# An attention and routing pipeline: a tile's projection, picks and ranks on VectorE in three successive steps in place of two, and a new order of PE's and ScalarE's steps

## The chip, the cores and the metric

The kernel runs on one core of a Trainium2 chip. The metric is the device time of one execution in microseconds. PE is TensorE, DVE is VectorE, ACT is ScalarE, POOL is GpSimd, SP is SyncE, which issues most of the DMAs.

## The reference

```python
# x (32, 100, 256), ctx_768 (32, 361, 192); after it: 31 experts of 256, top 3
x = x + _L0_xattn_ref(_layernorm(x), ctx_768, ...)   # cross attention, one head of 256
x = x + _L0_ffn_ref(_layernorm(x), ...)              # mixture of experts

# _L0_ffn_ref
shared = _gelu(x @ ws1 + bs1) @ ws2 + bs2
aff = jax.nn.softmax(x @ Wr + br, axis=-1)
vals, idx = jax.lax.top_k(aff, K)                    # K = 3 of 31
# each expert: h = _gelu(x @ W1 + B1);  acc + g * (h @ W2 + B2), g the kept affinities
return shared + routed + x
```

## The kernel before

There are two units of work: 32 batches of 100 query tokens, and 25 tiles of 128 tokens (3,200 tokens in all). `starts(i)` is the tile that begins in batch `i`, `ends(i)` the tile whose last token lies in batch `i`, or None; seven of the 32 batches have no start, seven no end, so some steps lack a tile at a stage. `ended(i)` counts the tiles that end by batch `i`.

The first part is a software pipeline. Each engine has its own `step(i)` function and runs it for `i` in `STEPS` (line 291), -2 to 35, in the order written, with semaphores between engines. In step `i`:

- DVE (line 717) takes statistics of the context batch `i+2` (`new`), normalises batch `i+1` (`met`) and x, takes the row maximum of the scores of batch `i-1` (`rated`, line 782), and works on tiles: `mixed = ends(i-2)` (residual, logit parts and residual statistics, lines 807 to 843), `routed = ends(i-3)` (logits `rec`, maximum, normalised row `h`, indices, picks, mask, then `slotf`, `slotp` and `slot`, which need the rank), `gated = ends(i-4)` (gates).
- POOL (line 516) turns variances into 1/sqrt for the context (`rs`, lines 521 and 523) and for the residual (`rrs`, lines 542 and 544, `ends(i-2)`), adds up the masks (`msum`, line 537), and scatters the rows of tile `ends(i-3)` to the experts' lists with three indirect DMAs (line 552), in this order.
- ACT (line 603) copies transposes from PSUM, takes the exponentials of scores (line 638) and logits (line 659).
- PE (line 1065) transposes probabilities of batch `i-2` (line 1076), x (line 1023) and context (lines 1033, 1034), makes scores of batch `i-1`, mixes batch `i-2` with its probabilities (lines 1101, 1104), makes q, the output product `attn` of tile `ends(i-2)` (lines 1125, 1126), transposes `h` of tile `ends(i-3)` (line 1134) and makes its rank (lines 1141, 1142). `rank_ps` and `probs_ps` lie in one PSUM bank, so line 1072 lets the probability transposes wait for `slot_sum`.
- SP (line 356) loads context and x four steps ahead, one expert's weights a step, and sends a tile's residual and `h` rows out (`ends(i-4)`).

`resid`, `h_sb` and `slot` have four buffers, most other tiles of the pipeline two. After the pipeline PE counts the tokens of each expert (line 1206), DVE makes a table of 105 expert tiles, SP loads them by the table, and PE runs them (lines 1233, 1244, 1255); eight of the shared expert's products fill PE in between. The first ones are placed inside the steps: PE's `up_shared(0, 0)`, `up_shared(1, 1)` and `early(0)` behind step 33 (line 1196), `early(1)` behind step 34; DVE's `evac_shared(0)` and `(1)` behind steps 34 and 35 (line 911).

Of the kernel before, what the change touches and what calls it, by code (L numbers as in the profile page):

```python
# [118 lines left out]
def batch(i):  # L119
    return i if 0 <= i < B else None  # L120
# [7 lines left out]
def program(nc, x, ctx_t, cols, rows, wqt, wkt, wvt, wo, bo, w1, be1, w2, b2, wr, br, out):  # L128
# [8 lines left out]
    with stack:  # L137
# [153 lines left out]
        STEPS = range(-2, B + 4)  # L291
# [40 lines left out]
        def _(sp):  # L332
# [23 lines left out]
            def step(i):  # L356
# [24 lines left out]
                t = ends(i - 4)  # L381
# [90 lines left out]
        def _(pool):  # L472
# [43 lines left out]
            def step(i):  # L516
                b = batch(i + 2)
# [12 lines left out]
                t = ends(i - 3)  # L530
# [7 lines left out]
                t = ends(i - 2)  # L538
                if t is not None:
                    s = t % 2  # L540
                    pool.wait_ge(resid_stats, t + 1)
                    pool.tensor_tensor(rrs[s][:, 0:1], rmv[s][:, 1:2], eps_cols[:, 0:1], ALU.add).then_inc(resid_var, 1)
                    pool.wait_ge(resid_var, t + 1)
                    pool.tensor_tensor(rrs[s][:, 1:2], rrs[s][:, 0:1], mhalf[:, 0:1], ALU.pow).then_inc(resid_rstd, 1)  # L544
                t = ends(i - 3)
# [38 lines left out]
        def _(act):  # L584
# [18 lines left out]
            def step(i):  # L603
                b = batch(i - 2)
                if b is not None:
                    s = b % 2
                    act.wait_ge(probs_transposed, b + 1)
                    if b >= 2:
                        act.wait_ge(mix_made, b - 1)
                    act.activation(probs_t[s][:, 0:2, :], probs_ps[:, 0:2 * LQ].rearrange("p (t q) -> p t q", q=LQ), ACT.Copy)  # L610
                    act.activation(probs_t[s][0:KT[2], 2, :], probs_ps[0:KT[2], 2 * LQ:3 * LQ],  # L611
                                   ACT.Copy).then_inc(probs_t_copied, 1)
# [15 lines left out]
                if b is not None:  # L628
                    act.wait_ge(mix_made, b + 1)
                    act.activation(tok[:, 0, of_batch(b)], mix_ps[:, 0:LQ], ACT.Copy)  # L630
                    act.activation(tok[0:D2C, 1, of_batch(b)], mix_ps[0:D2C, LQ:2 * LQ], ACT.Copy).then_inc(mix_copied, 1)
                b = batch(i - 1)
                if b is not None:
                    s = b % 2
                    act.wait_ge(rowmax_made, b + 1)
                    if b >= 2:
                        act.wait_ge(probs_transposed, b - 1)
# [6 lines left out]
                if t is not None:  # L644
                    if t == 0:
                        act.wait_ge(qs_ready, 1)
# [683 lines left out]
```

## Time and profile before

| | us |
|---|---|
| median of 3 runs (506.53 to 510.08) | 507.89 |
| the profiled execution | 506.73 |
| its span, first to last instruction | 505.1 |
| PE busy in the span | 460.1 |
| DVE busy in the span | 359.1 |
| POOL busy in the span | 324.6 |

Busy times come from the profiler's records of that one execution. Issue of DMAs, waits and register work do not count as busy. In a row of a timeline the first number is the start in microseconds from the span's start, the second the duration, then engine, line and operation, what is written and read, and in brackets the idle time before it and what ended it.

### The profile page before, as it was taken

To read this page: it belongs to the slowest core of one execution; us is meant where nothing else is said; L and a number is where in the kernel's file an instruction comes from. 1 tells how busy PE (TensorE), PEld (TensorE's weight loads), DVE (VectorE), ACT (ScalarE), POOL (GpSimd) and SP (SyncE) were. 2 spreads that over 40 slices of the span, in tenths; PEclk is the share of its full clock that TensorE was granted. 3 is DMA by queue.
4 is the path that set the end of the run, shared out by engine and by line. 5 is a ranking of instruction groups with operands and counts; after the bars stand their busy time and mean duration, and the time that the engine had idled before them with its cause. 6 is when DMAs were issued, how large, how long until landed. Compare 5 with 4: busy or idle time off the path is not lost.

```text
span 505.1 us, 13609 instructions
## 1 busy us (share of the span) xinstructions
PE 460.1 (91%) x3168; PEld 400.1 (79%) x3168; DVE 359.1 (71%) x1614; ACT 246.2 (49%) x823; POOL 324.6 (64%) x382
## 2 busy tenths in 40 slices
PE   8798888889888898888999999999999999999992
PEld 8586766677676677667899888899999999999991
DVE  4949799797989889577366666676666766662784
ACT  1454655555564655555445445455555545543220
POOL 3325858585885858565088788888888888784000
PEclk9999999999999999999999999999999999999997
DMA  7554767767674983568289999998888889885999
GB/s 237 162 175 147 250 190 232 251 196 244 188 242 125 356 290 105 197 196 317 76 176 186 181 180 176 192 139 143 136 136 142 135 133 147 127 127 75 355 348 316
DMA packets 81152, 97.55 MB, mean 193 GB/s; under 512 B 9201, under 2 KB 65906, under 8 KB 81074
## 3 DMA queue, kind: packets, MB, share of 16 engines
q1 hardware_dynamic: 60786, 70.79, 46.3%
q0 software_dynamic: 19248, 25.40, 30.4%
q10 hardware_dynamic: 1040, 0.48, 0.6%
q8 instruction: 29, 0.48, 0.4%
q14 instruction: 49, 0.40, 0.2%
HBM read 54.91 MB, written 41.73 MB: 191 GB/s over the span
## 4 chain that ended last, share of the span: by engine, by line
PE 52%; DVE 14%; POOL 12%; DMA 5%; issue 5%; SPq 5%; ACT 1%; POOLq 0%; DVEq 0%; ACTq 0%
PE bank L1244 17%; PE bank L1255 16%; POOL expert_rows_in L552 6%; PE bank L1233 4%; DMA xt<-expert_rows_in 3%; DVE w_all L760 2%; POOL rrs L544 2%; POOL rs L523 2%; PE bank L1101 2%; DMA w_all<-sum 2%; PE bank L1089 1%; PE bank L1090 1%; SPq L465 1%; SPq L464 1%; PE bank L1104 1%
## 5 line engine op out<-in xcount | busy, mean ns | idle before, releaser
L574 POOL DMA_INDIRECT sum<-y_sb,token x105 | 167.4, 1594 | 52.6 <-issue 24.3
L672 ACT ACTIVATE up<-bank,b_all 128x128 f32<-128x128 f32 x260 | 81.3, 364 | 99.0 <-PE bank L1244 64.9
L1244 PE MATMUL bank<-xtt,w1b 128*128 128x128 f32 x840 | 111.2, 275 | 0.3 <-ACT xtt L698 0.3
L1255 PE MATMUL bank<-w_all,up 128*128 x420 | 108.7, 381 | 0.0
L1244 PEld LDWEIGHTS bank<-xtt,w1b 128*128 128x128 f32 x840 | 102.1, 192 | 0.7 <-ACT xtt L698 0.5
L967 DVE TENSOR_SCALAR y_sb<-bank,gate,inverse 128x256 f32<-128x256 f32 x105 | 57.1, 544 | 56.8 <-PE bank L1255 56.3
L552 POOL DMA_INDIRECT expert_rows_in<-xt,slot x75 | 79.1, 1055 | 21.2 <-issue 21.2
L1255 PEld LDWEIGHTS bank<-w_all,up 128*128 128x128 f32 x420 | 71.7, 191 | 5.8 <-issue 0.2
L698 ACT ACTIVATE xtt<-bank 128x256 f32<-128x256 f32 x105 | 40.2, 384 | 40.8 <-PE bank L1233 39.9
L959 DVE COPY w1b<-w_all 128x512 f32 x105 | 47.7, 454 | 17.0 <-PE bank L1244 5.1
L1233 PE MATMUL bank<-ident,xt 128*128 128x128 f32 x210 | 40.2, 274 | 1.4 <-DMA xt<-expert_rows_in 1.4
L1233 PEld LDWEIGHTS bank<-ident,xt 128*128 128x128 f32 x210 | 29.1, 141 | 13.2 <-DMA xt<-expert_rows_in 3.2
L638 ACT ACTIVATE w_all<-bank,negmax 100x361 f32<-100x361 f32 x32 | 18.0, 561 | 34.6 <-DVE negmax L782 34.6
L521 POOL TENSOR_TENSOR rs<-mv,eps_cols 128x4 f32<-128x4 f32 x32 | 6.7, 209 | 43.7 <-DVE mv L797 43.2
L523 POOL TENSOR_TENSOR rs<-rs,mhalf 128x4 f32<-128x4 f32 x32 | 33.1, 1033 | 2.5
L1101 PEld LDWEIGHTS bank<-w_all 128*128 128x128 f32 (+1 forms) x192 | 26.5, 191 | 9.1 <-ACT w_all L611 1.1
L760 DVE TENSOR_SCALAR w_all<-w_all,mv,rs 128x192 f32<-128x192 f32 x96 | 31.9, 387 | 0.3
L630 ACT ACTIVATE tok<-bank 128x100 f32<-128x100 f32 x32 | 8.1, 254 | 49.1 <-PE bank L1104 49.1
L724 DVE BATCH_NORM_STATS2 c<-w_all 128x6 f32<-128x192 f32 x96 | 27.4, 341 | 0.0
L1101 PE MATMUL bank<-w_all 128*128 128x100 f32 (+1 forms) x192 | 26.0, 271 | 0.9 <-ACT w_all L611 0.9
L1151 PEld LDWEIGHTS bank<-tok,w_all 128*128 128x128 f32 x200 | 25.7, 191 | 1.0
L1151 PE MATMUL bank<-tok,w_all 128*128 128x128 f32 x200 | 26.5, 276 | 0.0
(198 smaller groups left out, 918.2 us busy)
## 6 DMA issues: line engine op xcount, KB each, us to landing
xt<-expert_rows_in SPq DMA_DIRECT2D x105, 132.0 KB
w_all<-in_w SPq DMA_DIRECT2D x47, 256.0 KB, 4.5
w_all<-in_ctx SPq DMA_DIRECT2D x32, 288.0 KB, 3.1
w_all<-sum SPq DMA_DIRECT2D x15, 384.0 KB, 6.8
sum<-pad_rows SPq DMA_DIRECT2D x1, 3328.0 KB, 13.7
w_all<-in_x SPq DMA_DIRECT2D x25, 128.0 KB, 3.6
sum<-y_sb SPq DMA_DIRECT2D x25, 128.0 KB, 4.0
sum<-xt SPq DMA_DIRECT2D x25, 128.0 KB, 4.4
```

What stands on the lines that cost most here:

```text
L523: pool.tensor_tensor(rs[s][:, 1, :], rs[s][:, 0, :], mhalf[:, :], ALU.pow).then_inc(ctx_rstd, 1)
L552: pool.indirect_dma_start(xs, bass.IndirectOffsetOnAxis(ap=slot[s4][:, k:k + 1], axis=0), h_sb[s4][:, :], None).then_inc(scattered[s4], 16)
L574: pool.indirect_dma_start(sums[s], bass.IndirectOffsetOnAxis(ap=token[sx][:, 0:1], axis=0), y_sb[sx][:, :], None, compute_op=ALU.add).then ...
L672: ins = act.activation(up[s][:, m * P:m * P + P], up_ps[s][:, m * P:m * P + P], ACT.Gelu, bias=b1_all[:, e, m:m + 1].rearrange("p o n -> p ...
L760: ins = dve.tensor_scalar(z[s4][:, k, 0:D2], c_sb[s4][:, k, :], mv[s][:, k, 0:1], rs[s][:, 1, k:k + 1], ALU.subtract, ALU.mult)
L959: dve.tensor_copy(w1b[n.slot(2)][:, :], w1_all[:, bass.ds(e, 1), :].rearrange("p o n -> p (o n)"))\
L967: dve.tensor_scalar(y_sb[sx][:, :], down_ps[s], gate[s][:, 0:1], inverse[s][:, 0:1], ALU.mult, ALU.mult).then_inc(y_made, 1)
L1101: pe.matmul(mix_ps[:, 0:LQ], z[s4][0:KT[k], k, 0:P], probs_t[s][0:KT[k], k, :], start=(k == 0), stop=(k == 2))
L1151: mm = pe.matmul(up_ps[s][:, m * P:m * P + P], w1_all[:, NE, c * INTER + m * P:c * INTER + m * P + P], tok[:, c, cut(t)], start=(c == 0), ...
L1233: mm = pe.transpose(tile_ps[s][:, c * P:c * P + P], xt[sx][:, c * P:c * P + P], ident[:, :])
L1244: mm = pe.matmul(up_ps[s][:, m * P:m * P + P], w[:, c * INTER + m * P:c * INTER + m * P + P], xtt[s][:, c * P:c * P + P], start=(c == 0), ...
L1255: mm = pe.matmul(down_ps[s], up[s][:, m * P:m * P + P], w, start=(m == 0), stop=(m == 1))
```

## The change

A tile's work on DVE is spread over three steps: `mixed = ends(i-3)`, `routed = ends(i-4)` and `ranked = ends(i-5)` (rank, slots and gates). The instructions of the three are interleaved anew, the projection first, the row maximum ahead of the context normalisation. `STEPS` has one step more. POOL's `rrs` moves to the front of its step, for `ends(i-3)`; `msum` is for `ends(i-4)`, the scatters for `ends(i-5)`. PE's step begins with the x and context transposes; rank stands behind the mix and, like `h`, belongs to `ends(i-5)`. ACT copies x and context, then the probabilities, and takes the scores' exponential ahead of the mix copies. The core of the diff:

```diff
-        STEPS = range(-2, B + 4)
+        STEPS = range(-2, B + 5)
@@ SP, step
-                t = ends(i - 4)
+                t = ends(i - 5)
                 if t is not None:
                     sp.wait_ge(h_made, t + 1)
@@ POOL, step: rrs first
             def step(i):
+                t = ends(i - 3)
+                if t is not None:
+                    s = t % 2
+                    pool.wait_ge(resid_stats, t + 1)
+                    pool.tensor_tensor(rrs[s][:, 0:1], rmv[s][:, 1:2], eps_cols[:, 0:1], ALU.add).then_inc(resid_var, 1)
+                    pool.wait_ge(resid_var, t + 1)
+                    pool.tensor_tensor(rrs[s][:, 1:2], rrs[s][:, 0:1], mhalf[:, 0:1], ALU.pow).then_inc(resid_rstd, 1)
                 b = batch(i + 2)
...
-                t = ends(i - 3)
+                t = ends(i - 4)
                 if t is not None and t < TILES - 1:
...
-                t = ends(i - 2)
-                if t is not None:
...
-                t = ends(i - 3)
+                t = ends(i - 5)
                 if t is not None:
                     s4 = t % SLOTS
                     pool.wait_ge(slots_made, t + 1)
@@ DVE, step
-                mixed, routed, gated = ends(i - 2), ends(i - 3), ends(i - 4)
+                mixed, routed, ranked = ends(i - 3), ends(i - 4), ends(i - 5)
@@ PE, step
             def step(i):
+                if i > 0 and starts(i) is not None:
+                    turn_x(starts(i))
+                if i > 0 and batch(i) is not None:
+                    turn_ctx(i)
                 b = batch(i - 2)
...
-                    if ended(i - 4) > 0:
-                        pe.wait_ge(slot_sum, ended(i - 4))
+                    if ended(i - 6) > 0:
+                        pe.wait_ge(slot_sum, ended(i - 6))
...
-                if i > 0 and starts(i) is not None:
-                    turn_x(starts(i))
-                if i > 0 and batch(i) is not None:
-                    turn_ctx(i)
...
+                t = ends(i - 5)
+                if t is not None:
+                    s = t % 2
+                    pe.wait_ge(mask_made, t + 1)
+                    if t >= 1:
+                        pe.wait_ge(msum_made, t)
+                        pe.wait_ge(slot_sum, t)
+                    pe.matmul(rank_ps, tri[:, :], mask[s][:, :], start=True, stop=False)
+                    pe.matmul(rank_ps, ones[:, :], msum[s][:, :], start=False, stop=True).then_inc(rank_made, 1)
...
-                t = ends(i - 3)
+                t = ends(i - 5)
                 if t is not None:
                     pe.wait_ge(h_made, t + 1)
```

The order of DVE's step, before and after (m, r, k, g: an instruction of the mixed, routed, ranked, gated tile):

```
before: statistics of new x3 | g rsum | r rec | g gates | r max | r h | normalise met x3 | r indices |
        normalise x | r who | statistics of new x | row maximum | r picks | aggregate new | r mask |
        m rinv, x_part | r slotf | m resid, logit_part | r slotp | m statistics | r slot | m aggregate
after:  statistics of new x3 | m rinv, x_part | r rec | m resid, logit_part | r max | m statistics |
        row maximum | m aggregate | r indices | normalise met x3 | r who | k slotf | normalise x | r picks |
        k slotp | statistics of new x | r mask | k slot | aggregate new | k rsum | r h | k gates
```

ACT's step, after: x copy, context copies, probability copies, the logits' exponentials of `ends(i-5)`, the scores' exponential, mix copies, q copies, h copy of `ends(i-5)`, negated maximum of `ends(i-4)`. Before: probability copies, x copy, context copies, mix copies, scores' exponential, negated maximum of `ends(i-3)`, q copies, logits' exponentials and h copy of `ends(i-3)`.

## Rows read from the trace of the kernel before

**Rows 1.** The page, part 1: busy us, share of the span, instructions

```profile
PE 460.1 (91%) x3168; PEld 400.1 (79%) x3168; DVE 359.1 (71%) x1614; ACT 246.2 (49%) x823; POOL 324.6 (64%) x382
```

**Rows 2.** Windows: stretch, length, busy PE, PEld, DVE, ACT, POOL, clock, DMA

```profile
43.09:209.60 166.51, 144.29 (x1020) 115.97 (x1021) 142.77 (x694) 95.09 (x368) 121.57 (x195) 1.00 0.68 218
...
244.79:460.00 215.21, 213.52 (x1496) 195.31 (x1495) 139.43 (x631) 106.81 (x318) 172.01 (x115) 1.00 0.87 148
```

**Rows 3.** Waits, 43 to 209.6 us: waiter, releaser, us in total, times, longest

```profile
POOL rs L521 <- DVE mv L797: 17.7, 5, 3.7
PEld bank L1141 <- DVE mask L805: 17.1, 20, 1.6
...
PE bank L1076 <- DVE slotf L816: 7.8, 21, 0.4
DVE rec L735 <- POOL rrs L544: 4.1, 14, 0.4
```

**Rows 4.** Timeline of PE: starts of steps 4, 5, 15, 16 and 31

```profile
36.17 0.43 PE L1076 MATMUL bank<-ident,w_all 100*128 100x100 f32 x3
...
43.09 0.45 PE L1076 MATMUL bank<-ident,w_all 100*128 100x100 f32 x3 [0.37 <-DVE slotf L816]
...
100.96 0.46 PE L1076 MATMUL bank<-ident,w_all 100*128 100x100 f32 x3 [0.37 <-DVE slotf L816]
...
106.46 0.38 PE L1134 MATMUL bank<-ident,xt 128*128 128x128 f32 x2
...
107.49 0.45 PE L1076 MATMUL bank<-ident,w_all 100*128 100x100 f32 x3 [0.37 <-DVE slotf L816]
...
209.60 0.43 PE L1076 MATMUL bank<-ident,w_all 100*128 100x100 f32 x3
```

**Rows 5.** Timeline of POOL: one full step, and a scatter beside an idle DVE

```profile
107.25 0.21 POOL L521 TENSOR_TENSOR rs<-mv,eps_cols 128x4 f32<-128x4 f32 x1
...
110.02 1.03 POOL L552 DMA_INDIRECT expert_rows_in<-xt,slot  x1 [0.19 <-issue]
111.36 0.97 POOL L552 DMA_INDIRECT expert_rows_in<-xt,slot  x1 [0.30 <-issue]
112.63 1.38 POOL L552 DMA_INDIRECT expert_rows_in<-xt,slot  x1 [0.30 <-issue]
114.03 0.21 POOL L521 TENSOR_TENSOR rs<-mv,eps_cols 128x4 f32<-128x4 f32 x1
...
118.94 0.96 POOL L552 DMA_INDIRECT expert_rows_in<-xt,slot  x1 [0.30 <-issue]
```

**Rows 6.** Timeline of DVE: one full step from its first instruction, and the next

```profile
102.06 0.85 DVE L724 BATCH_NORM_STATS2 c<-w_all 128x6 f32<-128x192 f32 x3
...
105.72 0.51 DVE L782 TENSOR_REDUCE negmax<-bank 100x1 f32<-100x361 f32 x1
...
108.59 0.85 DVE L724 BATCH_NORM_STATS2 c<-w_all 128x6 f32<-128x192 f32 x3
...
109.86 0.25 DVE L735 SCALAR_TENSOR_TENSOR rec<-logit_part,rrs,br_s 128x31 f32<-128x31 f32 x1 [0.36 <-POOL rrs L544]
```

**Rows 7.** Groups by line, 43 to 209 us: busy us, mean ns | idle before

```profile
L552 POOL DMA_INDIRECT expert_rows_in<-xt,slot x63 | 67.3, 1069 | 17.9 <-issue 17.9
```

**Rows 8.** Timelines of PE, POOL and SP where the expert tiles begin

```profile
224.72 0.70 PE L1126 MATMUL bank<-fold_o,tok 96*128 96x319 f32 x2
...
229.02 0.59 PE L1161 MATMUL bank<-b_all,gates_t 128*128 128x256 f32 x2
...
232.49 0.18 PE L1206 MATMUL bank<-mask,ones 128*128 128x31 bf16 x1
...
244.79 0.60 PE L1233 MATMUL bank<-ident,xt 128*128 128x128 f32 x4
...
234.76 0.96 POOL L552 DMA_INDIRECT expert_rows_in<-xt,slot  x1 [0.30 <-issue]
...
240.96 4.79 SPq L445 DMA_DIRECT2D xt<-expert_rows_in  x5
```

More of the change, by code:

```diff
@@ L787, in step @@
                                       ALU.is_equal).then_inc(picks_made, 1)
+                if ranked is not None:
+                    dve.wait_ge(slot_sum, ranked + 1)
+                    dve.tensor_tensor(slotp[k2][:, :, :], picks[k2][:, :, :],
+                                      slotf[k2][:, :].unsqueeze(1).to_broadcast([P, TOP, NE]),
+                                      ALU.mult).then_inc(slot_picks, 1)
+                if new_x is not None:
+                    dve.wait_ge(x_in[new_x % 8], (new_x // 8 + 1) * 16)
+                    dve.bn_stats(x6[new_x % 2][:, :], x_sb[new_x % 8]).then_inc(x_stat6, 1)
+                if routed is not None:
+                    dve.wait_ge(picks_made, routed + 1)
+                    if routed >= 2:
+                        dve.wait_ge(msum_made, routed - 1)
+                        dve.wait_ge(gates_made, routed - 1)
+                    with nc.allow_low_precision(reason="zeros and ones"):
+                        dve.tensor_reduce(mask[r2][:, :], picks[r2][:, :, :].rearrange("p k e -> p e k"), AX.X,
+                                          ALU.add).then_inc(mask_made, 1)
+                if ranked is not None:
+                    dve.wait_ge(slot_picks, ranked + 1)
+                    if ranked >= SLOTS:
+                        dve.wait_ge(scattered[k4], (ranked // SLOTS) * 16 * TOP)
+                    with nc.allow_low_precision(reason="row numbers, exact in float32"):
+                        dve.tensor_reduce(slot[k4][:, :], slotp[k2][:, :, :], AX.X, ALU.add).then_inc(slots_made, 1)
                 if new is not None:
@@ L834, in step @@
[L834 to L843 removed]
+                    dve.tensor_scalar(h_sb[r4][:, 0:D1], resid[r4][:, :], rmv[r2][:, 0:1], rrs[r2][:, 1:2], ALU.subtract,
+                                      ALU.mult).then_inc(h_made, 1)
@@ L1126, in step @@
                     pe.matmul(attn_ps, tok[0:QX, 1, cut(t)], fold_o1[:, :], start=False, stop=True).then_inc(attn_made, 1)
-                t = ends(i - 3)
+                t = ends(i - 5)
                 if t is not None:
```

197 lines of the change are left out of this document (81 added, 116 removed).

## The prediction

> **What bounds the kernel now.** I read the page first, then the busy time by stage, then the waits inside the long pipelined stage, then the timelines of PE, POOL and DVE over single steps, and last the timeline of the handover to the expert stage.
>
> The page has PE busy for 460.1 us, 91% of the span of 505.1 us [rows 1]; the profiled execution lasted 506.73 us, so 1.6 us lie around the span, and it stands 1.16 us below the median of the three runs (507.89). My sum is made against 506.73. The stages [rows 2] show two different kernels in one. From 244.8 to 460 us (expert tiles) PE is busy 213.5 of 215.2 us: nothing that this change does can shorten that. From 43.09 to 209.60 us, 26 steps of the attention and routing pipeline (step 5 to step 30, by the first probability transpose of each [rows 4]), no engine is full: PE 144.3, DVE 142.8, POOL 121.6 of 166.5 us. POOL's busy time hides its descriptor issue: between its 63 scatters in this stage 17.9 us are "issue" [rows 7], during which it can do nothing else, and its other instructions stand about 0.08 us apart (some 5 us in all), so POOL is really taken for 121.6 + 17.9 + 5 = 144.5 us. Three engines need 142.8 to 144.5 us and the stage takes 166.5: 5.5 to 5.6 us of work in a step of 6.40 us. The missing 0.85 us a step is hand-over.
>
> The waits say which [rows 3]: PE waits 17.1 us (20 times) in front of the rank product for `mask`, then 7.8 us (21 times) in front of the next probability transpose for `slotf`; POOL waits 17.7 us for the context statistics (5 times, the steps without a tile), and DVE 4.1 us for `rrs`. This is one chain: a tile's logits, maximum, indices, picks and mask run through a whole DVE step, PE's rank product at the end of that PE step needs the mask, `slotf` needs the rank, and PE's next step begins only after `slotf`, because rank and probability transposes share a bank. In a full step PE's own work from the transposes to the end of the last `attn` product is 106.46 - 100.96 = 5.50 us, and the step takes 6.53 [rows 4].
>
> **The change, part by part.**
>
> *Removed from PE's path.* Rank, h and the `slotf` guard now belong to `ends(i-5)` and `ended(i-6)`: their mask was made a DVE step earlier. I cost the two waits at zero. That leaves PE 5.50 + 0.30 (h transposes and rank, my estimate beside the 0.38 us span of the former [rows 4]) = 5.8 us in a full step, 4.4 to 5.5 where a tile's parts are missing.
>
> *x and context first on PE; ACT in the same order.* PE's 0.84 us of x and context transposes now precede the probability transposes. ACT copies context (two copies) ahead of the probabilities, and the mix product waits for the latter; PE's scores product (1.2 us) lies between and covers this to within 0.1 us. No cost; without that cover it would be about 0.5 us a step.
>
> *Row maximum first; DVE spread over three steps.* No instruction is added to a tile. A full DVE step takes 108.59 - 102.06 = 6.53 us now [rows 6], about 0.25 of it waiting for rank and `rrs`; in the new order the dependent instructions have others between them, so I take 6.28. Counting along the new order with the same spacings, `rec` comes 1.0 us into the step, the residual statistics are ready at 2.75, the row maximum starts at 2.2 (3.7 before), the context normalisation runs from 2.95 to 3.9, and the context statistics come at 5.7. Steps that lack a tile's projection, picks or rank are 1.2, 1.25 and 0.7 us shorter, and these now fall in three successive steps.
>
> *POOL.* Its rsqrt for the tile (`rrs`) moves from behind the context's to the front of POOL's step, fed a step later. Work unchanged: a full POOL step is 114.03 - 107.25 = 6.78 us, of which 4.01 are three scatters [rows 5]. So POOL is slower than DVE in a full step by 0.5 us and falls behind; it catches up in the steps without a scatter. What is late next is `rrs`: it is queued behind the previous step's scatters, and DVE's `rec`, 1.0 us into the step, waits for it, with all of DVE behind it. Followed through the nine steps 9 to 17 (two gaps), with DVE's own sum 48.7 us and POOL's 50.2: DVE stalls at `rec` where POOL has three or more full steps behind it, by 1.7, 0.8, 1.3 and 0.8 us, 4.6 us together, so 53.3 us for nine steps, 5.93 a step. From DVE's measured busy time the same stalls give (142.8 + 26 x 0.51) / 26 = 6.0. I take 5.95: 26 x (6.40 - 5.95) = **11.7 us saved**. Bounds: POOL at its floor all the time, 166.5 - 144.5 = 22 us; no lag absorbed at all (each step the longest of the three engines), 6.22 a step, 5 us.
>
> *The port between DVE and POOL.* The third scatter of a full step takes 1.38 us and 0.96 us where DVE stands idle [rows 5]; the first two take about 1.0 while DVE is just as busy, so the row leaves open what does it, and I keep 4.01 us a tile. The Trainium skill ("SBUF — State Buffer", section "Who interferes with whom") says that a VectorE instruction with two SBUF inputs and a GpSimd instruction that reads SBUF exclude each other, the loser blocking for the whole instruction. By the row alone the sum stays at 11.7 us; by that rule a denser DVE would slow POOL further, which is the second rival below.
>
> *First steps.* Step 4 (36.17 to 43.09, 6.92 us [rows 4]) has no rank, h or routing any more and needs about 5.1: **1.8 us saved** (0 to 3).
>
> *SP.* The rows of a tile leave one step later, behind `h_made` of the step before; the context load waits for a normalisation now 2 us later in DVE's step. The loads run two steps ahead, so I cost this at nothing; in step 24 SP also issues the pad fills, and if that cover is gone, DVE waits for context near step 27, for which the range holds some 4 us.
>
> *The tail.* One step more, and tiles 21 to 24 scatter later. Call A the end of the last `attn` product: 224.72 + 0.70 = 225.4, which is 15.8 us after step 31 began [rows 4, 8]. Steps 31 to 33 lose the wait of the row maximum behind `rec` and need, by PE's products and the copies between them, about 5.2 + 4.5 + 4.8 = 14.5: **1.3 saved**. After A, before: the counts product at A + 7.1, first tile loads at A + 15.5, last scatter over at 235.72 = A + 10.3, first tile transposed at A + 19.4 [rows 8]. After: tile 24's projection shares its DVE step with rank 22, which PE does only behind the first shared expert product (ended at 229.02 + 0.59 = A + 4.2), and the routing of tile 24 stands behind that product's evacuation. Counts then come near A + 9.9 (2.8 later, bounds 1.5 and 5). POOL has four tiles to scatter from A - 0.8 on: 4 x 4.0 and 1.7 for the last `rrs`, `msum` and a wait, A + 16.9. Landing and address reads put the first loads at A + 19.6 in place of A + 15.5, if they take half of the 5.2 us that lie between 235.72 and 240.96 now; PE's shared products (12.3 us from the counts) end near A + 22.2. First tile at about A + 23: **3.6 us lost** (2.5 to 6.5).
>
> *Sum:* 506.73 - 11.7 - 1.8 - 1.3 + 3.6 = 495.5; with half a microsecond for small gaps, **496 us**.
>
> **The rivals.**
>
> *No lag absorbed.* POOL's 6.78 us stays the pace of every full step, since `rec` and the normalisation wait for POOL's last result anyway; for it speaks that full steps already stand at 6.78 with `rec` waiting 0.36 us for `rrs` [rows 5, 6]; against it, that results are now asked for a step later. 26 x (6.40 - 6.22) = 4.7 saved, 1.8 and 1.3 as above, 3.6 lost: 506.73 - 4.2 = 502.5.
>
> *POOL slowed by a DVE that never rests (slower).* If all three scatters take the third's 1.38 us, a tile costs POOL (1.38 - 1.03) + (1.38 - 0.97) = 0.76 us more, 5.3 us in seven scatter steps of nine: 55.5 a nine, and with the forecast's ratio of stalls (53.3 / 50.2) 58.9, 6.55 a step, 3.9 us lost over 26 steps. With 3.1 saved and 3.6 plus 4 x 0.76 = 6.6 lost elsewhere: 506.73 + 7.4 = 514. It decides from some 0.45 us a tile on. Against it: 0.96 to 1.03 us for the first two scatters under a busy DVE. The Trainium skill's rule on the shared port ("SBUF — State Buffer", same section) would act in this way; so far the trace bears it out in one scatter of three.
>
> *POOL at its floor.* The lag never reaches `rec`: 22 + 3.1 - 3.6 = 21.5 saved, 485 us. Against it: the 1.25 us that `rrs` can be late are used up after three full steps.
>
> *The tail takes more.* The same 26 steps, but the first tile 8 us later relative to A in place of 3.6, since POOL has more than four tiles left there: 506.73 - 14.8 + 8 = 499.9. It lies in the forecast's own range, and reaches the 1% only with a pace above 6.02.
>
> **How the numbers follow.** Forecast 0.60 (own range 490 to 501), no lag absorbed 0.22, slower POOL 0.10, floor 0.08. The forecast is the likeliest case's, 496. About 1% (5 us) is what a measurement can tell from no change. Faster by over 1% (below 501.7): 0.57 of the forecast's, the floor's 0.08, and 0.05 of the first rival, 0.70. Within 1%: 0.03, 0.17 and 0.03 of the slower case, 0.23. Slower: 0.07. The range, 490 to 507, leaves out the floor and the slower case: 0.18.
>
> **What would show it.** Right: the 26 steps from step 5 to step 31 take about 155 us, PE's waits for `mask` and `slotf` are gone (below 2 us together), DVE's wait at `rec` for `rrs` grows from 4 to about 13 us, POOL idles under 10 us there, and PE shows a gap ahead of the first tile. Wrong: a new PE wait of the same size (for the probability copies or the x normalisation), scatters with a mean above 1.2 us (mean now 1.07 [rows 7]), DVE waiting for loads near step 27, or a first tile more than 6 us later relative to A.

## The result, and the profile after

The changed kernel takes 494.64 us (median of 10 runs, 491.85 to 496.61), the kernel before on the same chip 509.26 (10 runs): ratio 0.971 (0.968 to 0.975). Forecast were 496 us and a range of 490 to 507. The two profiled executions, 494.66 and 506.73 us, differ by 12.1 us, as their spans do; the medians differ by 14.6, since the profiled execution of the kernel before lies 2.5 us under its median. The stages below account for the 12.1. One execution of run 9 below (499.60 us) was in a slower state and is left out of its median.

Part 1 of the page, of the changed kernel:

```profile
span 493.0 us, 13630 instructions
PE 459.3 (93%) x3168; PEld 399.0 (81%) x3168; DVE 352.2 (71%) x1614; ACT 249.3 (51%) x823; POOL 325.3 (66%) x382
```

The work is the same as before (PE 460.1 us [rows 1]); it is packed more tightly. For the stages I cut both traces at the same events: the start of the scores product of step 5, that of step 31, A (the end of the last `attn` product), and the first transpose of an expert tile. By PE's timeline they lie at 44.23, 210.49, 225.42 and 244.79 us before, and at 40.10, 193.59, 207.47 and 232.34 after:

| us | before | after | saved | forecast |
|---|---|---|---|---|
| start to step 5 | 44.23 | 40.10 | 4.1 | 1.8 |
| 26 steps, 5 to 30 | 166.26 | 153.49 | 12.8 | 11.7 |
| step 31 to A | 14.93 | 13.88 | 1.05 | 1.3 |
| A to the first tile | 19.37 | 24.87 | -5.5 | -3.6 |
| first tile to the end | 260.31 | 260.66 | -0.35 | 0 |

Busy times of the changed kernel in step 2, in the 26 steps and from A to the first tile (columns as in [rows 2]: PE, PEld, DVE, ACT, POOL, granted clock, DMA share, GB/s):

```profile
23.77:29.40 5.63, 5.25 (x45) 4.50 (x44) 3.87 (x16) 3.33 (x11) 2.20 (x4) 1.00 0.76 235
40.10:193.59 153.49, 142.62 (x1021) 114.03 (x1020) 137.03 (x699) 97.48 (x366) 112.35 (x188) 1.00 0.71 228
...
207.47:232.34 24.87, 21.55 (x126) 18.60 (x125) 14.99 (x72) 12.68 (x39) 12.72 (x15) 0.86 0.67 235
```

The waits of POOL, DVE and PE in the 26 steps of the changed kernel (two of PE's, 2.0 us together, and all of ACT's and PEld's left out):

```profile
POOL expert_rows_in L552 <- issue: 19.5, 57, 0.7
POOL rs L528 <- DVE mv L833: 12.2, 7, 1.8
DVE rec L740 <- POOL rrs L523: 11.7, 11, 1.4
...
PE bank L1135 <- ACT tok L650: 6.0, 10, 1.0
...
POOL rrs L521 <- DVE rmv L765: 3.3, 2, 1.8
DVE negmax L761 <- PE bank L1091: 3.1, 9, 0.7
PE bank L1024 <- ACT tok L657: 2.9, 4, 0.8
...
DVE c L726 <- DMA w_all<-in_ctx: 0.4, 1, 0.4
```

PE's waits for `mask` and `slotf` [rows 3] are no longer among them; what PE mainly waits for now, the mix copies (L650) and the copy of q (L657), adds to 8.9 us. DVE stands at `rec` for 11.7 us. The chain of waits says who sets the pace. Its shares by line in the 26 steps, of the kernel before and then of the changed one (the rows end where the view cuts them):

```profile
by line: POOL expert_rows_in L552 18.2%; issue 10.2%; DVE w_all L760 6.5%; POOL rrs L544 6.0%; POOL rs L523 5.6%; PE bank L1101 3.1%; PE bank L1090 2.9%; PE bank L1089 2.9%; PE bank L1104 2.5%; DVE y_sb L821 2.1%; PE bank L1076 2.1%; PE ban
```

```profile
by line: POOL expert_rows_in L552 36.6%; issue 22.4%; POOL rs L530 9.1%; POOL rrs L523 4.9%; POOL rs L528 2.9%; DVE w_all L776 2.9%; POOL msum L544 2.2%; POOL rrs L521 1.8%; DVE x L809 1.6%; POOL x_dev L536 1.2%; DVE r L757 1.1%; DVE picks 
```

Before, the chain went round all engines. After, POOL's instructions are 58.7% of it: 36.6% the scatters, the rest the roots, `msum` and `x_dev`. The 22.4% of issue are not split by engine there; POOL's issue between its scatters, 19.5 us in the waits above, would be 12.7% of the stage. One POOL step of the changed kernel that makes both roots and three scatters but no `msum`, from its first instruction to the next step's (timeline of POOL):

```profile
116.05 0.20 POOL L521 TENSOR_TENSOR rrs<-rmv,eps_cols 128x1 f32<-128x1 f32 x1
...
119.00 1.04 POOL L552 DMA_INDIRECT expert_rows_in<-xt,slot  x1 [0.56 <-issue]
120.34 0.96 POOL L552 DMA_INDIRECT expert_rows_in<-xt,slot  x1 [0.30 <-issue]
121.61 0.96 POOL L552 DMA_INDIRECT expert_rows_in<-xt,slot  x1 [0.31 <-issue]
122.60 0.20 POOL L521 TENSOR_TENSOR rrs<-rmv,eps_cols 128x1 f32<-128x1 f32 x1
```

That is 6.55 us. Steps that make `msum` as well take 6.7 to 6.8 (6.84 and 6.71 from the context's roots at 74.47 and 86.61 us to the next ones), as I had counted (6.78).

### The profile page after: what moved, and what is told of

It is laid out like the page before. It is cut to its first block, busy times and chain, and to the rows that moved or that the text cites. A ratio compares the mean times of both kernels' runs of the same rounds, so it can differ in the third digit from the quotient of the medians.

```text
span 493.0 us, 13630 instructions
## 1 busy us (share of the span) xinstructions
PE 459.3 (93%) x3168; PEld 399.0 (81%) x3168; DVE 352.2 (71%) x1614; ACT 249.3 (51%) x823; POOL 325.3 (66%) x382
## 3 DMA queue, kind: packets, MB, share of 16 engines
q10 hardware_dynamic: 1040, 0.48, 0.6%
## 4 chain that ended last, share of the span: by engine, by line
PE 41%; POOL 20%; issue 12%; DMA 8%; DVE 7%; SPq 5%; ACT 1%; POOLq 1%; DVEq 0%; ACTq 0%
PE bank L1247 14%; PE bank L1258 14%; POOL expert_rows_in L552 12%; DMA sum<-y_sb,token 5%; PE bank L1236 4%; POOL rs L530 3%; DMA xt<-expert_rows_in 2%; POOL rrs L523 2%; DMA w_all<-sum 2%; PE bank L1163 2%; SPq L463 1%; SPq L464 1%; SPq L465 1%; PE bank L1154 1%; POOL sum L574 1%
## 5 line engine op out<-in xcount | busy, mean ns | idle before, releaser
L574 POOL DMA_INDIRECT sum<-y_sb,token x105 | 170.2, 1621 | 48.6 <-issue 25.5
L552 POOL DMA_INDIRECT expert_rows_in<-xt,slot x75 | 74.8, 998 | 25.7 <-issue 25.4
L960 DVE COPY w1b<-w_all 128x512 f32 x105 | 46.5, 443 | 15.8 <-PE bank L1247 5.4
L1102 PEld LDWEIGHTS bank<-w_all 128*128 128x128 f32 (+1 forms) x192 | 23.9, 190 | 13.1 <-ACT w_all L625 12.9
L776 DVE TENSOR_SCALAR w_all<-w_all,mv,rs 128x192 f32<-128x192 f32 x96 | 30.1, 371 | 0.2
L1163 PE MATMUL bank<-w_all,up 128*128 128x256 f32 x100 | 27.5, 399 | 2.0 <-issue 1.1
L1102 PE MATMUL bank<-w_all 128*128 128x100 f32 (+1 forms) x192 | 27.8, 281 | 0.8 <-ACT w_all L625 0.8
L1154 PE MATMUL bank<-tok,w_all 128*128 128x128 f32 x200 | 27.2, 281 | 0.0
```

The source lines that it names most:

```text
L552: pool.indirect_dma_start(xs, bass.IndirectOffsetOnAxis(ap=slot[s4][:, k:k + 1], axis=0), h_sb[s4][:, :], None).then_inc(scattered[s4], 16)
L574: pool.indirect_dma_start(sums[s], bass.IndirectOffsetOnAxis(ap=token[sx][:, 0:1], axis=0), y_sb[sx][:, :], None, compute_op=ALU.add).then ...
L960: dve.tensor_copy(w1b[n.slot(2)][:, :], w1_all[:, bass.ds(e, 1), :].rearrange("p o n -> p (o n)"))\
L1102: pe.matmul(mix_ps[:, 0:LQ], z[s4][0:KT[k], k, 0:P], probs_t[s][0:KT[k], k, :], start=(k == 0), stop=(k == 2))
L1154: mm = pe.matmul(up_ps[s][:, m * P:m * P + P], w1_all[:, NE, c * INTER + m * P:c * INTER + m * P + P], tok[:, c, cut(t)], start=(c == 0), ...
```

## The experiments

Theory: three things must come together, PE freed of the mask and the rank, the row maximum early, and `rrs` early; what is left is POOL's length in the steps that scatter. Rivals: one of the three does it alone, the new order of PE and ACT does it, or DVE's wait at `rec` is itself what the steps still lose. No run below leaves the rank at its old place with the other two early; that the rank has to move as well is not shown. Runs 1, 2, 4, 6 and 7 were measured on one chip, 3, 8, 10 and 11 on a second, 5, 9 and 12 on a third. Each row below is one profiled execution, cut at the four events above; ratios are to the kernel before in the same runs.

| kernel | to step 5 | 26 steps | 31 to A | A to tile | rest | median, ratio |
|---|---|---|---|---|---|---|
| 1 rank alone later | 43.84 | 170.38 | 14.57 | 20.11 | 259.20 | 510.89, 1.006 (1.002 to 1.009) |
| 2 `rrs` at its old place | 40.15 | 170.10 | 13.87 | 24.62 | 259.36 | 509.32, 1.002 (0.999 to 1.006) |
| 3 maximum late | 43.76 | 193.38 | 17.00 | 22.90 | 262.16 | 539.59, 1.058 (1.048 to 1.068) |
| 4 maximum late, old PE and ACT orders | 42.37 | 178.12 | 13.82 | 22.20 | 258.69 | 520.50, 1.025 (1.019 to 1.032) |
| 5 one more power on POOL | 41.46 | 170.57 | 16.58 | 24.49 | 261.50 | 517.25, 1.022 (1.019 to 1.026) |
| 6 `rrs` before the third scatter | 40.10 | 151.53 | 13.88 | 24.85 | 259.04 | 492.30, 0.967 (0.960 to 0.973) |
| 7 old PE and ACT orders | 39.06 | 152.30 | 13.81 | 23.80 | 259.23 | 491.40, 0.966 (0.962 to 0.971) |
| 8 old PE order | 39.95 | 153.76 | 14.15 | 25.24 | 261.60 | 494.84, 0.970 (0.961 to 0.980) |
| 9 old ACT order | 39.83 | 153.80 | 13.82 | 24.92 | 260.83 | 494.85, 0.976 (0.971 to 0.981) |
| 10 runs 6 and 7 together | 39.82 | 150.94 | 13.82 | 25.09 | 261.23 | 491.13, 0.963 (0.954 to 0.972) |
| 11 tail | 39.79 | 153.33 | 13.89 | 21.91 | 261.68 | 493.67, 0.968 (0.958 to 0.979) |
| 12 runs 6, 7 and 11 together | 39.23 | 151.25 | 13.82 | 22.87 | 260.13 | 489.62, 0.969 (0.966 to 0.972) |

Where two kernels have the same code in a stage, it shows how far a stage can be trusted: the 26 steps agree to 0.3 us (after and 11: 153.49, 153.33; 10 and 12: 150.94, 151.25), the stretch to step 5 varies by up to 0.6 (after, 2, 6, 11: 39.79 to 40.15; 10 and 12: 39.82, 39.23), and the last stage, the same everywhere, lies between 258.7 and 262.2. The whole times carry that spread, so differences of 2 us between variants are read from the stages.

**1. Only the rank moved.** The kernel before, with rank, slots and gates one step later, the scatters too; maximum, `rrs` and orders as they were.

```diff
@@ PE, step: rank goes ahead of the q product
-                t = ends(i - 3)
+                t = ends(i - 4)
@@ POOL, step: scatters
-                t = ends(i - 3)
+                t = ends(i - 4)
@@ DVE: slotf, slotp, slot for `gated` in place of `routed`, gates behind slot
```

> The kernel before with one part alone: only rank, slots, gates and scatters move one step later (rank behind the mix, slots of ends(i-4)); projection and picks, POOL's rrs, PE's and ScalarE's order stay. Theory: PE's waits for mask and slotf (24.9 us) vanish, but the projection still ends DVE's step and rec still follows its rrs at once, so a part comes back as waits at rec: the 26 steps 157 to 163 us in place of 166.3, the time 498 to 504 us. Rival (the rank's chain was all of it): 26 steps near 153, the time 494 to 497 us.

Both theory and rival missed: no gain. Waits in the 26 steps of this kernel:

```profile
POOL rs L521 <- DVE mv L801: 26.4, 12, 3.9
...
PE bank L1077 <- ACT w_all L638: 16.3, 19, 1.4
DVE slotf L774 <- PE bank L1116: 10.8, 7, 3.3
```

PE's two waits are gone, and 16.3 us of a wait for the exponential stand in their place, because the row maximum is still late. It is even later than before: this edit puts `slotf` ahead of the maximum in DVE's step (behind it in the kernel before), and `slotf` waits 10.8 us for the rank. A later rank with `slotf` behind the maximum was not run. As run, the 0.85 us a step of hand-over that I read from [rows 3] was not a price that goes when those waits go.

**2. `rrs` at its old place.** The changed kernel, but POOL computes `rrs` behind the context's root again, with the new, later step.

```diff
@@ POOL, step: moved from the front to behind msum
+                t = ends(i - 3)
+                if t is not None:
...
+                    pool.tensor_tensor(rrs[s][:, 1:2], rrs[s][:, 0:1], mhalf[:, 0:1], ALU.pow).then_inc(resid_rstd, 1)
                 t = ends(i - 5)
```

> The changed kernel with one part undone: POOL's rrs stands behind the context's 1/sqrt and msum again, ahead of the scatters, still for ends(i-3). Theory: rrs must then wait for the context statistics at the end of DVE's step and is ready some 1 us after the place of rec in the next step; some 20 waits of about 1 us, the 26 steps 160 to 168 us, the time 501 to 509 us. Rival (only the depth of the pipeline matters, the place of rrs does not): within 3 us of 494.6.

The whole gain of the 26 steps is lost, and a little more than the theory had (170.10 us; 160 to 168 expected). Waits there:

```profile
POOL rs L521 <- DVE mv L833: 36.3, 15, 4.6
DVE rec L740 <- POOL rrs L544: 31.9, 21, 2.1
...
PE bank L1135 <- ACT tok L650: 15.3, 15, 1.8
```

The two engines wait for each other in turn: DVE at `rec`, early in its step, for a root that stands behind the context's root; POOL at that one for `mv`, which DVE makes at the end of the same step.

**3. The row maximum late.** The changed kernel, its maximum behind the slot products. This is later than in the kernel before, where the maximum stood ahead of `slotf`.

```diff
@@ DVE, step: moved down
-                if rated is not None:
...
-                    dve.tensor_reduce(negmax[s][:, :], bank[s][0:LQ, 0:LK], AX.X, ALU.max, negate=True).then_inc(rowmax_made, 1)
...
+                if rated is not None:
...
+                    dve.tensor_reduce(negmax[s][:, :], bank[s][0:LQ, 0:LK], AX.X, ALU.max, negate=True).then_inc(rowmax_made, 1)
                 if routed is not None:
                     dve.wait_ge(picks_made, routed + 1)
```

> The changed kernel with the row maximum back at its late place, behind the slot products and ahead of the mask. Theory (the row maximum's early place carries the gain together with the place of rrs; rank one step later alone gave nothing, since PE then waited 16 us in front of the probability transposes for the exponential): the maximum moves about 3 us later in VectorE's step, PE again waits for the exponential in most steps, the 26 steps go from 153.5 back to 163 to 170 us, median 503 to 511. Rival (x and context transposes, 0.84 us, and the scores product now stand where PE would wait, so the late maximum is covered): 26 steps 153 to 156 us, median 494 to 498.

The direction was the theory's, the size was not: 39.9 us more in the 26 steps. Timeline of one such step:

```profile
142.13 0.52 DVE L809 TENSOR_REDUCE negmax<-bank 100x1 f32<-100x361 f32 x1
...
142.68 0.56 ACT L645 ACTIVATE w_all<-bank,negmax 100x361 f32<-100x361 f32 x1 [2.11 <-DVE negmax L809]
...
143.14 0.24 ACT L649 ACTIVATE tok<-bank 128x100 f32<-128x100 f32 x1
...
148.33 0.18 PE L1116 MATMUL bank<-msum,ones 128*128 128x31 bf16 x1
...
148.54 0.19 DVE L786 TENSOR_TENSOR slotf<-bank,iota_slot 128x31 f32<-128x31 f32 x1 [0.74 <-PE bank L1116]
...
149.64 0.52 DVE L809 TENSOR_REDUCE negmax<-bank 100x1 f32<-100x361 f32 x1
```

It is a ring of 7.5 us: maximum, exponential, mix copies (which ACT's new order puts behind the exponential), `attn`, then the next PE step up to its rank, `slotf`, and the next maximum, which DVE takes only behind `slotf` (there DVE waits 29.6 us for the rank in the 26 steps). The clock fell there too (0.94 in the 26 steps), and PE's busy time grew to 156.5 us.

**4. The row maximum late, with the old orders.** As 3, with PE's and ACT's orders of the kernel before, so that the mix copies stand ahead of the exponential.

```diff
@@ ACT, step (and PE: x and context behind the probability transposes)
                     act.activation(tok[0:D2C, 1, of_batch(b)], mix_ps[0:D2C, LQ:2 * LQ], ACT.Copy).then_inc(mix_copied, 1)
+                b = batch(i - 1)
...
+                    act.activation(probs[s], bank[s][0:LQ, 0:LK], ACT.Exp, bias=negmax[s][:, 0:1]).then_inc(probs_made, 1)
```

> The changed kernel with the row maximum at its late place, as in the run that gave 539.6 us, and both TensorE's and ScalarE's orders undone, so that ScalarE copies the mix products before it takes the exponential. Theory (the late maximum cost 40 us in the 26 steps because in the changed order of ScalarE the mix copies, and with them the attn product, the next PE step and the next scores, stand behind the exponential: a ring of 7.5 us a step): with the mix copies ahead of the exponential the ring is open, the late maximum delays only the next probability transposes, and the 26 steps take 156 to 166 us, median 496 to 508. Rival (the late maximum itself closes the ring through the exponential, the probability copies and VectorE's step, whatever ScalarE's order): 26 steps over 180 us, median over 520. A median below 494 would say that the early maximum is not needed at all with the old orders.

The 26 steps lie between the two, the median, 520.50, is the rival's: the open ring gives back 15.3 of the 39.9 us. Against run 7, which has the same orders and the early maximum, the late one costs 25.8 us (178.12 - 152.30), with PE 19.9 us at the exponential and DVE 27.2 us behind the routing's exponentials, which ACT takes after it. So a maximum behind `slotf` loses more than the whole gain with either order. Its old place, ahead of `slotf`, was not run with the rest of the change; what it would cost there is not shown.

**5. More work for POOL.** One more power of 128x4 per tile, behind the scatters, into columns that nobody reads.

```diff
+                    pool.tensor_tensor(spare[:, 4 * t:4 * t + 4], eps_cols[:, :], mhalf[:, :], ALU.pow)
```

> The changed kernel with one more elementwise power on 128x4 columns (1.0 us, as the one of the context's statistics takes) on GpSimd behind the three scatters of each tile, into columns that nobody reads. Theory (GpSimd sets the pace of the steps that scatter: what it does more in a scatter step comes back in full as VectorE's wait at rec, except where it catches up): some 20 tiles scatter in the 26 steps, of which the catching up takes a third to a half: 10 to 15 us more in the 26 steps (163 to 168 us), median 505 to 510, and the wait at rec grows from 11.7 to over 20 us. Rival (GpSimd's 16 us of idle time take most of it up, since the next wait is PE's or VectorE's own length): 2 to 6 us more, median 497 to 501.

The cost is more than the theory had. 18 of these powers lie in the 26 steps of this run, 18.7 us of work (1,040 ns each), and the steps take 17.1 us more (the rest of the 21.6 us between the two spans, 514.6 and 493.0, lies ahead of and behind them). Waits there:

```profile
DVE rec L742 <- POOL rrs L524: 26.0, 13, 2.7
...
POOL rs L529 <- DVE mv L835: 12.2, 7, 1.8
```

POOL's idle time for `mv` is the same 12.2 us as without the extra work: it doesn't absorb it. In the changed kernel each of these seven waits follows a step without a scatter; behind a step that scatters POOL has none. So in the scatter steps POOL sets the pace. A part of the 17.1 may be TensorE's: its clock was 0.95 there.

**6. `rrs` before the third scatter** of the step before, so one scatter earlier in POOL's queue than in the change, where it heads the next step.

```diff
+                    scatter(s4, 0)
+                    scatter(s4, 1)
+                t = ends(i - 2)
...
+                if ends(i - 5) is not None:
+                    scatter(s4, 2)
```

> The changed kernel with POOL's 1/sqrt of the next tile taken between its second and its third scatter, in place of ahead of the next step. Theory (POOL's queue sets the pace: rrs stands behind three scatters and DVE waits for it at rec, 11.7 us in steps 5 to 30): the wait at rec falls below 4 us, the 26 steps go from 153.5 to 146 to 148 us, the time to about 488 us. Rival (DVE's own work and the hand-over to PE set the pace, the wait at rec only fills slack): the wait moves to another line, the 26 steps stay within 2 us of 153.5, the time 493 to 496 us.

The 26 steps stay within the rival's 2 us; the median, 492.30, lies between the two. DVE's waits in its 26 steps:

```profile
DVE w_all L781 <- POOL rs L527: 5.8, 10, 0.7
...
DVE rec L745 <- POOL rrs L556: 2.6, 6, 0.4
```

The wait at `rec` fell by 9.1 us and the stage by 2.0. The rest became a wait of the context normalisation for the other root, which POOL makes next. DVE's wait at `rec` is where POOL's length shows, not what the steps lose.

**7 to 9. The orders of PE and ACT undone**, both, PE's alone, ACT's alone.

```diff
@@ PE, step (7, 8): behind the probability transposes in place of first
+                if i > 0 and starts(i) is not None:
+                    turn_x(starts(i))
+                if i > 0 and batch(i) is not None:
+                    turn_ctx(i)
@@ ACT, step (7, 9): the probability copies first, the mix copies ahead of the exponential
+                b = batch(i - 2)
...
+                    act.activation(probs_t[s][0:KT[2], 2, :], probs_ps[0:KT[2], 2 * LQ:3 * LQ],
+                                   ACT.Copy).then_inc(probs_t_copied, 1)
                 t = starts(i)
```

> The changed kernel with the order of PE's head and of ScalarE undone: probability transposes first, then x and context; ACT copies the probabilities first, the mix ahead of the exponential, the logits' exponentials late. Theory: DVE and POOL pace the 26 steps, so they stay within 3 us of 153.5; the first steps lose up to 2.3 us, since PE's transposes of step 2 stand behind the first exponential again; 494 to 499 us. Rival (a good part of the gain is this order): 501 us or more, with PE waiting at its first product of a step.

> The changed kernel with TensorE's order alone undone (probability transposes first, then x and context), ScalarE's order as changed. Undoing both gave 491.4 us. Theory (what costs is PE's wait at the head of the step for ScalarE's copy of the projections, 2.9 us in four of the 26 steps and some 0.3 us a step in steps 2 and 3, since the x transpose now has nothing ahead of it): the median falls as with both undone, 491 to 492.5, and that wait is under 1 us. Rival (what costs is ScalarE's order, context copies ahead of the probability copies, or the tail): 494 to 495.5.

> The changed kernel with ScalarE's order alone undone (probability copies first, then x and context, mix copies ahead of the exponential), TensorE's order as changed. Undoing TensorE's alone gave 494.8 us, both 491.4. Theory (what costs is that ScalarE's mix copies stand behind the exponential and so behind the row maximum, and PE waits for them in front of the attn product, 6.0 us in ten of the 26 steps): that wait falls below 3 us, 26 steps 151 to 152.5 us, median 491 to 492.5. Rival (only the two orders together fit; with TensorE's new order the probability transposes come after x and context, and ScalarE, which now wants them first, holds up the context copies and the scores product): a wait of PE for the context copies, 26 steps 154 to 158 us, median 495 to 500.

Run 7's median, 491.40, lies below its expectation: without the new orders the 26 steps take 1.2 us less, and the first steps, which were to lose up to 2.3 us, gain as well. From the scores product of step 2 to that of step 5 it takes 15.87 us (23.19 to 39.06) against 16.33 (23.77 to 40.10); runs 10 and 12, which share its code there, take 15.88, runs 2, 6 and 11, which share the change's, 16.32 to 16.33. Neither order undone alone gains anything (153.76 and 153.80): run 8 went the rival's way, and so did run 9 by its time, though not by the wait that the rival named. PE's waits are merely exchanged there:

```profile
PE bank L1024 <- DVE w_all L795: 9.9, 12, 1.6
PE bank L1135 <- ACT tok L631: 2.3, 5, 0.5
```

In run 9 the waits for the copies fell, and PE waits 9.9 us for the x normalisation in their place, at the same pace. In whole times the gain of run 7 can't be told from the change (0.966 and 0.971, intervals overlapping); the stages are what speaks for it.

**10. Runs 6 and 7 together.**

> The changed kernel with both TensorE's and ScalarE's orders undone, and the reciprocal root for a tile's residual put on GpSimd between the second and the third scatter of the step before. Each alone gave 491.4 and 492.3 us, from 494.6. Theory (two different waits, VectorE's at rec for rrs and PE's at the x transpose): the gains add, 489 us (488 to 490.5), and the 26 steps take about 150.3 us. Rival (both take from the same slack; PE with 142 us of work and the copies it waits for is then the bound): 491 to 492.5, 26 steps 151.5 to 152.5 us.

In the 26 steps the two gains nearly add (150.94, as the theory had it within 0.7); the whole time, 491.13, is the rival's, with 261.23 us in the last stage, which this edit doesn't touch.

**11. The tail.** The first two shared down products one PE step later, behind steps 34 and 35, and their evacuations one DVE step later too.

```diff
                     up_shared(1, 1)
-                    early(0)
                 if i == B + 2:
+                    early(0)
                     up_shared(2, 2)
+                if i == B + 3:
                     early(1)
@@ DVE: evac_shared(0) and (1) behind steps 35 and 36
```

> The changed kernel with the first two shared expert down products moved behind the PE steps 34 and 35 (before: 33 and 34), and their evacuations on VectorE one step later as well. Theory (in the tail the rank of tile 22 stands behind the first down product, VectorE waits 2.1 us for it, PE idles 3.3 us in all between the end of the last attn product, A, and the first tile, and the granted clock of that stretch is 0.86): the wait goes, counts come near A + 7.5 in place of A + 9.2, the first tile near A + 21 to A + 22.5 in place of A + 24.9, median 491 to 493; if the clock stays at 1.00 there, the lower end. Rival (the first tile is held by its loads, which follow the last scatter at A + 17.2, and those follow the routing of tile 24, not the rank): first tile at A + 23.5 to A + 25, median 494 to 495. The 26 steps stay at 153.5 us.

PE's timeline behind the counts, of the changed kernel:

```profile
215.54 0.19 PE L1115 MATMUL bank<-mask,tri 128*128 128x31 bf16 x1 [0.98 <-DVE mask L816]
...
216.77 1.19 PE L1154 MATMUL bank<-tok,w_all 128*128 128x128 f32 x8
219.10 2.05 PE L1163 MATMUL bank<-w_all,up 128*128 128x256 f32 x4 [1.15 <-issue]
220.94 1.06 PE L1164 MATMUL bank<-b_all,gates_t 128*128 128x256 f32 x2
221.79 1.92 PE L1154 MATMUL bank<-tok,w_all 128*128 128x128 f32 x8
223.50 1.54 PE L1163 MATMUL bank<-w_all,up 128*128 128x256 f32 x4
224.88 0.59 PE L1164 MATMUL bank<-b_all,gates_t 128*128 128x256 f32 x2
225.31 0.30 PE L1218 MATMUL bank<-diag,ones 128*128 128x315 bf16 x1
```

And of run 11, with the stage's busy times in a fence of their own:

```profile
218.26 1.10 PE L1163 MATMUL bank<-w_all,up 128*128 128x256 f32 x4 [1.20 <-issue]
...
221.82 0.30 PE L1219 MATMUL bank<-diag,ones 128*128 128x315 bf16 x1
...
229.96 0.44 PE L1237 MATMUL bank<-ident,xt 128*128 128x128 f32 x2 [0.63 <-DMA xt<-expert_rows_in]
```

```profile
207.01:228.92 21.91, 19.09 (x127) 16.37 (x125) 14.49 (x72) 12.56 (x39) 12.74 (x15) 1.00 0.72 252
```

The same products between the gelu's wait and the table product take 6.21 us in the changed kernel (219.10 to 225.31) and 3.56 in run 11 (218.26 to 221.82). In the changed kernel the granted clock is 0.50 from 217.7 to 224.5 us, the lower of TensorE's two levels, 1.2 in place of 2.4 GHz; with counts 0.4 us earlier that is the 3.0 us of A + 24.87 against A + 21.91. Of these, 0.6 go to a wait of the second tile for its load, which now shows. That the edit keeps the clock up is not shown: runs 3 and 4, without it, stood at 1.00 in this stretch as well (22.90 and 22.20 us). The stages went the theory's way, but for the counts (A + 8.8, not 7.5); the whole time, 493.67, lies between theory and rival and can't be told from the change's.

**12. All that gained something**, runs 6, 7 and 11.

> The three edits that gained something by themselves, together: rrs between the second and third scatter, TensorE's and ScalarE's orders undone, and the first two shared down products behind the PE steps 34 and 35. Theory (the stages add up: 26 steps 150.9 us, steps 31 to A 13.8 us, A to the first tile 22 us in place of 25 since the clock stays at 1.00 there): some 5 us under the changed kernel in its stages, of which the expert stage gives about one back because its second tile waits for its load; median 488.5 to 490.5. Rival (the tail's gain is given back whole, as when it was tried alone): 491 to 492.

The median is in the theory's range. Its span, 487.3 us, is 5.7 under the changed kernel's, 2.2 of it in the 26 steps and 2.0 between A and the first tile, where the clock was 1.00 again. But the kernel before was faster in these runs too (506.35), and by the ratios, 0.969 against 0.971, it isn't shown to beat the change.

## Why the prediction was right, and where it was wrong

- **The pace** (11.7, measured 12.8): 5.90 us a step against 5.95. The rival without absorbed lag (161.6 us for the steps) is refuted, and so is the floor (144.5). The wait at `rec` came to 11.7 us of about 13.
- **"Work unchanged" on POOL** failed for the 26 steps, in two ways that I hadn't separated. With the scatters two PE steps later, 19 tiles and not 21 scatter inside the 26 steps: 57 scatters, not 63. And they take 1,005 ns, not 1,069. POOL is taken for 112.4 us busy, 19.5 of issue and some 6 of spacing, 138 us in place of my 144.5. So it idled 15.5 us where I said under 10, of which 6.5 lie ahead of the first scatter (53.20 us); run 5 shows that this slack is not where it would help. The pace came out all the same because I had built it on DVE's sum with stalls, 53.3 us for nine steps, 154 for 26; from POOL's context root at 69.82 us to the one nine steps on, at 123.43, it is 53.6.
- **"Removed from PE's path"** was told as a part that frees PE by itself. Run 1 shows no gain from it alone; runs 2 and 3 show none where `rrs` or the maximum is late. The 13.5 us that DVE waited for `attn` in the kernel before, which I hadn't shown, went as well. The wait before:

```profile
DVE rinv L810 <- PE bank L1126: 13.5, 6, 2.6
```

- **x and context first, "no cost"** failed by about 1.7 us: 1.2 in the 26 steps and 0.5 in steps 2 to 4 (run 7). The cover that I named, the scores product, is nearly enough for the probability copies: PE shows no wait for them, but its weight load for the mix waits 10.3 us in the 26 steps, and the first mix products (L1102) take 22.6 us in place of 21.0 in run 7. No single one of the two orders carries the loss (runs 8, 9); which hand-over it is stays open.
- **The first steps** (1.8, measured 4.1): step 4 is right (7.17 to 5.38 us by its scores products). What I left out, 2.3 us, lies between the scores products of steps 1 and 3: 1.9 us up to that of step 2 and 0.7 in step 2. The early maximum helps there too: with the late one, runs 3 and 4 take 7.8 and 6.9 us from the scores product of step 1 to that of step 2, the change 5.3. Before, PE stood 2.62 us for the first exponential and then had a granted clock of 0.83; after, it stood 1.87 us for the copy of q, and had 1.00 (its row for 23.77 to 29.40 is above). PE's timeline and the busy times of step 2, of the kernel before:

```profile
23.18 0.48 PE L1076 MATMUL bank<-ident,w_all 100*128 100x100 f32 x3 [2.62 <-ACT w_all L638]
...
25.43 1.41 PE L1089 MATMUL bank<-w_all,tok 128*100 128x361 f32 x2
```

```profile
25.43:31.80 6.37, 6.29 (x46) 5.07 (x45) 2.03 (x11) 3.33 (x10) 1.21 (x2) 0.83 0.61 190
```

- **The tail** (3.6 lost, measured 5.5, inside 2.5 to 6.5): counts came at A + 9.2 (A + 9.9 forecast), the last scatter ended at A + 17.2 (A + 16.9), the first loads left at A + 20.7 (A + 19.6). The step that failed is the next: the shared products take 15.6 us from the counts, not 12.3, so they and not the loads hold the first tile, and the gap ahead of it that I announced isn't there. Of the 3.3 us, 2.65 are the lower clock (6.21 against 3.56 above) and the rest mostly the wait for the gelu, whose table load of 1.28 us now ends 1.7 us after the counts product begins, 0.2 us before the change.
- **Loads**: DVE waited for context once, 0.4 us. Costing SP at nothing was right.
- **The port.** I gave slower scatters 0.10; in the mean they became faster (1,069 to 1,005 ns). What changed most is the third scatter: about 1.37 us in 11 of the 21 tiles before, 0.96 to 0.99 in the 19 after. In those 11, `picks` on DVE begins 0.29 to 0.30 us into the scatter (at 112.93 us in the one of [rows 5]); in the changed kernel neither `picks` nor `slotp` lies beside any third scatter of the 26 steps. I had not foreseen that the new order of DVE would take this overlap away. That the overlap is the cause is argued from the rows alone, not shown: in other runs some `picks` and `slotp` begin 0.2 to 0.3 us into a scatter that takes 0.96. The Trainium skill ("SBUF — State Buffer", section "Who interferes with whom") says that a VectorE instruction with two SBUF inputs and a GpSimd instruction that reads SBUF exclude each other. `picks` has two such inputs, so the slow scatters before agree with that rule, and the faster ones after do not speak against it.

The chances: the forecast's own case came true, in its own range, by a total in which two terms were missed by 2 us each with opposite signs (the first steps and the tail). That these cancel is luck; the pace, the largest term, is not.

## What to carry to other kernels

When several engines wait on one another in a ring, removing the largest wait alone can give nothing: name what each engine would wait for next, and move all of those results together. An instruction that waits delays all that stands behind it on its engine, so look at what a moved one now stands in front of (`slotf` ahead of the maximum in runs 1, 3 and 4). A wait that grows on a busy engine is not yet the loss; work added to the engine it waits for, or a result moved forward there, tells whether that engine's length or the order is the price. And an instruction that is moved by two steps leaves one stage and enters another: count it out of the first as well as into the second.

## What the runs showed of the hardware

- A late hand-over may cost twice: behind PE's gap of 0.98 us in the tail of the changed kernel (rows above) the granted clock fell from 1.00 to 0.50 at 217.7 us, and the products up to 224.5 us cost 2.65 us more. It had fallen before the gap of 1.15 us began (217.96), so that one did not cause it; and in run 11 the clock stayed at 1.00 over a gap of 1.20 us at the same place. Why it fell in the one and not in the other stays open. From 219.10 us on PE ran without a gap, at 0.50 until 224.5 and at 1.00 from there. The Trainium skill ("TensorE: Matmul & The Clock Gate", section "Part 1: The HAM clock gate (the "warmup" mystery)") says that activity is what releases a throttled clock; the rise at 224.5 us agrees.
- On DVE's side one instruction became slower: the cast of the expert indices takes 272 ns on average, 193 before. Groups by line, DVE, 26 steps, changed kernel, and two of its rows in the timeline:

```profile
L786 DVE CAST xt<-idx 128x3 f32<-128x3 uint32 x21 | 5.7, 272 | 0.0
```

```profile
102.58 0.16 DVE L786 CAST xt<-idx 128x3 f32<-128x3 uint32 x1
...
119.61 0.40 DVE L786 CAST xt<-idx 128x3 f32<-128x3 uint32 x1
```

The second lies inside the scatter that began at 119.00 (the POOL step above), the first beside no scatter. Being inside one is not enough: the cast at 78.50, 0.29 us into a scatter, takes 0.16. But the ten casts of the 26 steps that begin 0.61 to 0.68 us into a scatter all end 0.03 us before it does and take 0.38 to 0.40; in the kernel before, 14 begin 0.73 us into one, end 0.03 us before it too, and take 0.20 to 0.21. So in these rows a scatter that is 0.6 to 0.7 us old holds this cast until just before its own end. The 79 ns more on average cost 1.7 us of DVE's time in 21 tiles; what the cast and the scatter share wasn't tried.
